# Statistics, scale and load order regrouped in a GroupNorm and depthwise convolution kernel on eight cores

## The chip, the cores and the metric

The kernel runs on all eight NeuronCores of one Trainium2 chip. Each core has TensorE (matmuls; its weight loads are counted apart), VectorE, ScalarE and GpSimd, and SyncE, which here only issues DMAs. Cores 0 to 3 are one die, cores 4 to 7 the other. The cores work on separate channels and never wait for one another. The metric is the device time of the slowest core in microseconds; the kernel before takes 197.29 us (median of 3 runs, 196.21 to 198.31).

## The reference

The input x is float32, [32 images, 384 channels, 56, 56]. It is group-normalised (32 groups of 12 channels, eps 1e-5, no scale or offset), and five depthwise convolutions of the result and a bias are added to x:

```python
def _L0_conv_ref(x, w77, b77, w53, b53, w35, b35, w7w, w7h, w5w, w5h):
    bias = (b77 + b53 + b35)[None, :, None, None]
    out = dwconv(x, w77, 3, 3) + dwconv(x, w53, 2, 1) + dwconv(x, w35, 1, 2) + dwconv(dwconv(x, w7w, 0, 3), w7h, 3, 0) + dwconv(dwconv(x, w5w, 0, 2), w5h, 2, 0) + bias
    return out

def _gn(v, G=32, eps=1e-5):
    B_, C_, H_, W_ = v.shape
    g = v.reshape(B_, G, C_ // G, H_, W_)
    m = jnp.mean(g, axis=(2, 3, 4), keepdims=True)
    s = jnp.var(g, axis=(2, 3, 4), keepdims=True)
    return ((g - m) / jnp.sqrt(s + eps)).reshape(v.shape)

x = x + _L0_conv_ref(_gn(x), ...)
```

## The kernel before, in words

**Tiling.** A core has 48 channels, 4 groups of 12. The 128 partitions are 32 images times 4 quarters (Q) of 14 rows. A group has 3 chunks (NCH) of 4 channels (CHUNK). x lies in a ring of three groups (XRING); a chunk is loaded by four DMAs and stored by four, one for each quarter. All taps are first folded into one 7x7 kernel; the convolution is done on TensorE as matmuls of transposed tiles against bands of taps (`band`, `rband`, bias rows), which are loaded again for every chunk.

**A step** of the main loop is one channel i of group g; each engine has its own program of such steps and waits for the others by semaphores:

- TensorE: nine transposes and one of the leftover columns (`zr`) for channel i+2 (L939, L936), then the convolution of channel i in two halves of the image, h = 1 first, then h = 0: matmuls with the high part xT (L972, L976), then with the low part xL (L985). Before half 1 it waits for `y_ready` of the channel before, before half 0 for `half_added` of the channel before, as each half has one PSUM bank. In one step of a group the small matmul `share_triples` (L994) stands in half 0 between the xT and the xL matmuls; it spreads the statistics of the next group over the partitions.
- ScalarE: `take_second_half` (y, L660) for channel i, `normalise` (z, L637) for channel i+4, `high` (xT, L645) for channel i+3, and at each chunk's start `rest_copy` (zr, L652) behind them.
- VectorE: `add_half` (L829, it waits for `half_done[0]`), `low` (xL, L821) for channel i+2, and pieces of the statistics of later groups (`statistics`, L776).
- GpSimd: the rest of z (L521), `rest_high` (zf, L529), the add of the second half (L574), `rest_low` (zr, L536), and the padding rows of the next group (`pads`, L504).

**Statistics and scale.** A group's statistics are 21 pieces (7 for each chunk, `bn_stats`); the first piece of a chunk waits for the chunk's load. `N_EARLY[g]` pieces of group g+2 are already done in group g, behind those of group g+1. `upto` spreads the pieces that are still due evenly over the steps up to `TRIPLE_AT[g]`, and the early ones evenly over the steps behind it. At the end of step `TRIPLE_AT` VectorE aggregates (L790) and forms `spread` (L792); at the start of step `SPREAD_AT`, once TensorE's shared sum is there, it forms the variance (L798, L800); ScalarE takes the root at the end of step `ROOT_AT` (L625), VectorE the reciprocal and the scale behind `low` in step `RECIP_AT` (L805 to L815), GpSimd the padding values in step `VALUES_AT` (L542) and the pads in the steps of `PAD_STEPS`. Group g+1's first z is taken in step 8 of group g, on ScalarE and on GpSimd, and needs the scale and the pads of its chunk.

**SyncE's turns.** After the first loads SyncE has one turn for each chunk: wait for `half_done[0]` of the chunk's last channel, issue the loads of the next group's bands into this chunk's place (L335, L350, L356), wait for the chunk's sums, store it (L364), wait until the store of the chunk before has landed, and load the chunk that is eight chunks on into its place (L380). Only the first four turns have such a load: the third chunk of group 2 and the three of group 3. All these DMAs lie in one queue.

Of the kernel before, what the change touches and what calls it, by code (L numbers as in the profile page):

```python
# [4 lines left out]
def bass_groupnorm_dwconv_kernel(nc: bass.Bass, x, weights, out):  # L5
# [9 lines left out]
    GROUPS = C // CG  # L15
    Q = P // B
# [29 lines left out]
    CHUNK = 4  # L46
    NCH = CG // CHUNK
# [18 lines left out]
    XRING = 3  # L66
    AHEAD = XRING * NCH - 1
# [14 lines left out]

    Q_FIRST = 2

    N_EARLY = [14, 14, 0, 0]

    TRIPLE_AT, SPREAD_AT, ROOT_AT, RECIP_AT, VALUES_AT = zip((5, 7, 7, 7, 7), (2, 4, 4, 5, 4), (2, 4, 4, 5, 4), (2, 4, 4, 5, 4))

    PAD_STEPS = [{7: [(0, 0), (0, 1)], 9: [(1, 0)], 10: [(1, 1)]}] + [{6: [(0, 0)], 7: [(0, 1)], 9: [(1, 0)], 10: [(1, 1)]}] * (GROUPS - 1)

    PAD_STEPS_LAST = {1: (2, 0), 2: (2, 1)}
    N_STAT_STEPS = 2
# [16 lines left out]
    with ctx:  # L109
# [81 lines left out]
        x_stored = [sem(f"x_stored{k}") for k in range(NCH)]  # L191
# [46 lines left out]
        def wait(eng, semaphore, value):  # L238

            if value > 0:  # L240
                eng.wait_ge(semaphore, value)

        def last_group(g):
            return g == GROUPS - 1

        def later(g, i, d):

            g2, i2 = g + (i + d) // CG, (i + d) % CG
            return g2, i2, g2 < GROUPS
# [121 lines left out]
        @block.sync  # L371
        def _(sp):
            def load(g, slot, k, q0=0, q1=Q):

                for q in range(q0, q1):
                    top, rows = x_rows(q)
                    at = (top - (q * ROWS - PAD)) * W
                    src = bass.AP(x.tensor, (g * CG + k * CHUNK) * H * W + top * W,
                                  [[C * H * W, B], [H * W, CHUNK], [1, rows * W]])
                    sp.dma_start(xin[q::Q, slot, k * CHUNK:(k + 1) * CHUNK, at:at + rows * W],  # L380
                                 src).then_inc(x_loaded[slot][k], 16)

            def load_own(i):

                sp.dma_start(xin[:, 0, i, HALO:HALO + PIX],
                             bass.AP(x.tensor, i * H * W, [[C * H * W, B], [PIX, Q], [1, PIX]])).then_inc(own_loaded[i], 16)

            def load_bands(k):

                load_band(sp, 0, k)  # L390
                load_bias(sp, 0, k)
                load_rest(sp, 0, k)

            for i in range(CG):
                load_own(i)

            sp.wait_ge(chcol_ready, 1)
            sp.dma_start(bass.AP(chan_dram.tensor, 0, [[CHUNK, NB], [1, CHUNK]]), chcol[:, :]).then_inc(chan_saved, 16)
            sp.wait_ge(slots_zeroed, 2)
            load(1, 1, 0, 0, Q_FIRST)  # L400
            wait_saved(sp)
            load_bands(0)
            sp.dma_start(chan[:, :], bass.AP(chan_dram.tensor, 0, [[0, P], [1, C]])).then_inc(chan_loaded, 16)

            for e in range(NCH, AHEAD):
                if e == 2 * NCH:
                    sp.wait_ge(slots_zeroed, 4)
                load(e // NCH, e // NCH, e % NCH, Q_FIRST if e == NCH else 0)
                if e - NCH + 1 < NCH:
                    load_bands(e - NCH + 1)  # L410

            def steps(g):
                for k in range(NCH):
                    if not last_group(g):
                        wait(sp, half_done[0], g * CG + (k + 1) * CHUNK)
                        load_band(sp, g + 1, k)
                        load_bias(sp, g + 1, k)
                        load_rest(sp, g + 1, k)

                    if last_group(g) and k == NCH - 1:  # L420
                        for i in range(k * CHUNK, CG - 1):
                            sp.wait_ge(sum_done, g * CG + i + 1)
                            store_channel(sp, g, i)
                        continue
                    wait(sp, sum_done, g * CG + (k + 1) * CHUNK)
                    store(sp, g, k)

                    ahead = k + AHEAD
                    g2, k2 = g + ahead // NCH, ahead % NCH
                    if g2 < GROUPS:  # L430

                        before = g if k else g - 1
                        wait(sp, x_stored[(k - 1) % NCH], (before + 1) * (16 * Q))
                        load(g2, g2 % XRING, k2)

            for g in range(GROUPS):
                steps(g)
            for k in range(NCH):
                last = CHUNK if k == NCH - 1 else Q
                sp.wait_ge(x_stored[k], ((GROUPS - 1) * Q + last) * 16)  # L440

        @block.gpsimd
        def _(pool):
# [118 lines left out]
            def steps(g):  # L562
                for i in range(CG):
# [17 lines left out]
                    if not last_group(g):  # L581
                        for k, side in PAD_STEPS[g].get(i, []):
                            pads(g + 1, k, side)
# [7 lines left out]
        def _(act):  # L591
# [35 lines left out]
            def normalise(g, i):  # L627

                n = g * CG + i
                if g > 0 and i == 0:  # L630
                    act.wait_ge(norm_ready, g + 1)
                wait_pads(act, g, i)
                if n in (2, 3):
                    act.wait_ge(tiles_transposed, n)
                else:
                    wait(act, transposed, n - 1)
                nc.scalar.activation(z_tiles(n, 0, NT_ACT), x_tiles(g % XRING, i, 0, NT_ACT), ACT.Identity,  # L637
                                     bias=norm[:, g % XRING, 1:2], scale=norm[:, g % XRING, 0:1]).then_inc(z_ready, 1)
# [8 lines left out]
            def rest_copy(g, k):  # L647

                chunk = g * NCH + k
                act.wait_ge(rest_step, 2 * chunk + 1)  # L650
                wait(act, transposed, (chunk - 1) * CHUNK)
                nc.scalar.activation(zr[:, chunk % 2, :, 0:2 * RP].rearrange("p i (a b) -> p i a b", b=RP),  # L652
                                     zf[:, :, :].unsqueeze(2).to_broadcast([P, CHUNK, 2, RP]), ACT.Copy).then_inc(rest_step, 1)
# [73 lines left out]
            def steps(g):  # L727
                for i in range(CG):
                    if 0 < g * CG + i < LAST:
                        take_second_half(g, i)  # L730
                    g2, i2, there = later(g, i, 4)
                    if there:
                        normalise(g2, i2)
                    g2, i2, there = later(g, i, 3)
                    if there:
                        high(g2, i2)
                    g2, i2, there = later(g, i, 4)
                    if there and i2 % CHUNK == 0:
                        rest_copy(g2, i2 // CHUNK)
                    if not last_group(g):  # L740
                        if i == ROOT_AT[g]:
                            standard_deviation(g + 1)
# [340 lines left out]
```

## Time and profile before

| | us |
|---|---|
| median of 3 runs | 197.29 |
| the profiled execution | 195.42 |
| its span on the slowest core, core 1 | 193.6 |
| TensorE busy | 166.9 |
| VectorE busy | 149.8 |
| ScalarE busy | 144.3 |
| GpSimd busy | 131.7 |

The span is from the first to the last instruction of the slowest core. Busy time is the union of an engine's instructions. In the timelines "idle before" is the time in which the engine stood still ahead of an instruction, and "<-" names what ended it. Instructions of one kind that follow each other are merged into one row with their count. The page divides the span into 40 slices of 4.84 us.

### The profile page before, as it was taken

How to read it: one execution, taken by the hardware profiler on the slowest of the kernel's cores; microseconds unless marked ns; L12 is line 12 of the kernel's file. 1: busy time of each engine (PE TensorE's matmuls, PEld its weight loads, DVE VectorE, ACT ScalarE, POOL GpSimd, SP SyncE). 2: the span in 40 equal slices, each digit the busy share in tenths (PEclk: the TensorE clock that was granted, in tenths of full speed). 3: DMA queues.
4: the chain of work that ended last, by engine and by line, in shares of the span. 5: the costliest groups of instructions: out<-in, count | busy, mean ns of one | idle time of the engine just before them, and what ended most of it. 6: DMA issues, size and time to landing. Idle time of an engine off the chain costs nothing.

```text
span 193.6 us, 5050 instructions; the slowest of 8 cores (188.1 to 193.6 us)
## 1 busy us (share of the span) xinstructions
PE 166.9 (86%) x1938; PEld 156.6 (81%) x1938; DVE 149.8 (77%) x251; ACT 144.3 (75%) x185; POOL 131.7 (68%) x174
## 2 busy tenths in 40 slices
PE   0197978795997989998489999999999999999991
PEld 0134677694996879998389999999999999999991
DVE  5787666984999999998197889999775665755752
ACT  7362199797295599998347898997989989899630
POOL 7897059480663789786174888696778978867441
PEclk9999999999699999999958999999999999999997
DMA  5999959999999999998899999882904619071385
GB/s 154 244 303 312 202 176 295 307 276 317 347 281 337 348 300 297 289 245 311 251 263 319 227 288 331 314 267 89 354 4 162 231 31 349 14 292 45 128 326 213
DMA packets 17445, 47.63 MB, mean 246 GB/s; under 512 B 2168, under 2 KB 4701, under 8 KB 17422
## 3 DMA queue, kind: packets, MB, share of 16 engines
q1 hardware_dynamic: 17166, 46.69, 76.5%
q10 hardware_dynamic: 256, 0.63, 0.8%
q8 instruction: 15, 0.25, 0.6%
q14 instruction: 8, 0.07, 0.1%
HBM read 27.84 MB, written 19.47 MB: 244 GB/s over the span
## 4 chain that ended last, share of the span: by engine, by line
PE 44%; SPq 28%; DMA 16%; DVE 5%; issue 2%; ACT 2%; ACTq 1%; DVEq 0%
PE cps L972 19%; PE tps L939 14%; DMA xin<-in_x_dram 13%; SPq L380 11%; PE cps L985 9%; SPq L364 7%; SPq L335 5%; DMA bias_strip<-bstrip 3%; SPq L356 2%; SPq L350 1%; DVE xL L821 1%; DVE xin L829 1%; DVE bns L776 1%; ACT bstrip L696 1%; ACT rstrip L688 1%
## 5 line engine op out<-in xcount | busy, mean ns | idle before, releaser
L972 PE MATMUL cps<-band,xT 122*128 122x168 f16 (+1 forms) x864 | 78.0, 235 | 8.7 <-DVE xin L829 7.9
L574 POOL TENSOR_TENSOR xin<-xin,y 128x490 f32<-128x490 f32 x47 | 53.5, 1138 | 39.0 <-DVE xin L829 39.0
L645 ACT ACTIVATE xT<-tps 120x1280 f16<-120x1280 f32 x47 | 58.1, 1237 | 22.2 <-PE tps L936 22.2
L972 PEld LDWEIGHTS cps<-band,xT 122*128 122x128 f16 x864 | 63.8, 98 | 10.4 <-DVE xin L829 8.8
L821 DVE TENSOR_TENSOR xL<-tps,xT 120x1152 f16<-120x1152 f32 x47 | 63.4, 1349 | 1.8 <-ACT xT L645 1.8
L939 PE MATMUL tps<-ident,z 128*120 128x128 f32 x432 | 56.7, 278 | 2.1 <-ACT z L637 1.2
L939 PEld LDWEIGHTS tps<-ident,z 128*120 128x120 f32 x432 | 48.2, 140 | 3.6 <-issue 3.1
L637 ACT ACTIVATE z<-xin,norm 128x720 f32<-128x720 f32 x48 | 47.7, 995 | 2.1 <-DVE norm L815 1.9
L985 PE MATMUL cps<-band,xL 122*128 122x168 f16 (+1 forms) x432 | 46.6, 235 | 0.0
L829 DVE SCALAR_TENSOR_TENSOR xin<-cps,chan,xin 128x378 f32<-128x378 f32 (+1 forms) x49 | 29.8, 607 | 21.5 <-PE cps L985 21.1
L776 DVE BATCH_NORM_STATS2 bns<-xin 128x6 f32<-128x448 f32 x63 | 35.6, 613 | 7.8 <-DMA xin<-in_x_dram 7.8
L985 PEld LDWEIGHTS cps<-band,xL 122*128 122x128 f16 x432 | 33.0, 99 | 0.2 <-DVE xL L888 0.2
L660 ACT ACTIVATE y<-cps,chan 128x490 f32<-128x490 f32 x47 | 31.3, 667 | 2.1 <-PE cps L985 2.1
L521 POOL TENSOR_SCALAR z<-xin,norm 128x360 f32<-128x360 f32 x48 | 30.9, 644 | 2.2 <-ACT xin L708 1.5
L504 POOL TENSOR_SCALAR xin<-xin,inside,norm 128x672 f32<-128x672 f32 (+1 forms) x22 | 19.3, 878 | 0.1
L1012 PE MATMUL tps<-xin,neighbour 128*128 128x504 f32 x16 | 10.1, 765 | 10.4 <-DMA xin<-in_x_dram 10.3
L1012 PEld LDWEIGHTS tps<-xin,neighbour 128*128 128x128 f32 x16 | 3.5, 246 | 15.5 <-issue 15.5
L783 DVE BATCH_NORM_STATS2 bns<-xin 128x6 f32<-128x392 f32 x24 | 12.5, 557 | 3.5 <-DMA xin<-in_x_dram 3.1
L936 PE MATMUL tps<-ident,zr 128*120 128x128 f16 x48 | 10.5, 223 | 1.3 <-POOL zr L536 1.3
L536 POOL TENSOR_TENSOR zr<-zf,zr 128x160 f16<-128x160 f32 x12 | 5.9, 490 | 8.3 <-ACT zr L652 8.2
L976 PE MATMUL cps<-rband,xT 120*128 120x112 f16 x48 | 10.3, 215 | 0.0
L936 PEld LDWEIGHTS tps<-ident,zr 128*120 128x120 f16 x48 | 6.4, 135 | 1.7 <-POOL zr L536 1.5
(82 smaller groups left out, 81.7 us busy)
## 6 DMA issues: line engine op xcount, KB each, us to landing
out_dram<-xin SPq DMA_DIRECT2D x47, 392.0 KB, 5.2
xin<-in_x_dram SPq DMA_DIRECT2D x18, 560.0 KB, 11.4
xin<-in_x_dram SPq DMA_DIRECT2D x18, 476.0 KB, 12.4
xin<-in_x_dram SPq DMA_DIRECT2D x12, 392.0 KB, 8.9
rband<-rest_strip SPq DMA_DIRECT2D x12, 105.0 KB
band<-taps_strip SPq DMA_DIRECT2D x18, 56.2 KB
band<-taps_strip SPq DMA_DIRECT2D x3, 315.0 KB
band<-taps_strip SPq DMA_DIRECT2D x18, 28.1 KB
```

The source lines that it names most:

```text
L380: sp.dma_start(xin[q::Q, slot, k * CHUNK:(k + 1) * CHUNK, at:at + rows * W], src).then_inc(x_loaded[slot][k], 16)
L521: nc.gpsimd.tensor_scalar(z_tiles(n, NT_ACT, NT), x_tiles(g % XRING, i, NT_ACT, NT), norm[:, g % XRING, 0:1], norm[:, g % XRING, 1:2], ALU ...
L574: nc.gpsimd.tensor_tensor(xs, xs, y[:, i % 2, :].rearrange("p (r w) -> p r w", w=WIDTHS[1]), ALU.add).then_inc(sum_done, 1)
L637: nc.scalar.activation(z_tiles(n, 0, NT_ACT), x_tiles(g % XRING, i, 0, NT_ACT), ACT.Identity, bias=norm[:, g % XRING, 1:2], scale=norm[:, ...
L645: nc.scalar.activation(xT[0:KP, i % 3, :], tps[0:KP, i % 2, 0:(NT + 1) * P], ACT.Copy).then_inc(hi_ready, 1)
L660: nc.scalar.activation(y[:, i % 2, :].rearrange("p (r w) -> p r w", w=WIDTHS[1]), c_half(1), ACT.Identity, scale=chan[:, n:n + 1]).then_in ...
L776: return nc.vector.bn_stats(bns[:, s, :], xin[:, g % XRING, k * CHUNK:(k + 1) * CHUNK, at:at + STAT])
L821: nc.vector.tensor_tensor(xL[0:KP, i % 3, :], tps[0:KP, i % 2, 0:NT * P], xT[0:KP, i % 3, 0:NT * P], ALU.subtract).then_inc(lo_ready, 1)
L829: nc.vector.scalar_tensor_tensor(out=xs, in0=c_half(h), scalar=chan[:, n:n + 1], in1=xs, op0=ALU.mult, op1=ALU.add).then_inc(half_added, 1)
L939: return nc.tensor.transpose(tps[0:KP, i % 2, t * P:(t + 1) * P], z[:, i % 2, t * KP:(t + 1) * KP], ident[:, :])
L972: nc.tensor.matmul(dst[:, :, col:col + cols], xT[0:KB, i % 3, t * P:(t + 1) * P], mats[part][:, :, off:off + cols], start=(t, part) == (sp ...
L985: last = nc.tensor.matmul(dst[:, :, col:col + cols], xL[0:KB, i % 3, t * P:(t + 1) * P], mats[0][:, :, off:off + cols], start=False, stop= ...
```

## The change

`N_EARLY` goes from 14, 14 to 9, 7 pieces. With 21 pieces a group this makes 21 due and 9 early in group 0, 12 due and 7 early in group 1, 14 due in group 2. The aggregate stands at step 6 in each group and the sum, root, reciprocal and padding values at step 7 (before: aggregate at 5 and the rest at 7 in group 0, aggregate at 2 and the rest at 4 and 5 in the others). The two pads of the next group's first chunk stand both in step 7. On ScalarE `rest_copy` comes ahead of `high`. In SyncE's turn the load of x, with its wait for the store of the turn before, comes behind the bands and ahead of the wait for the sums and the store. The line numbers behind L737 fall by one.

```diff
-    N_EARLY = [14, 14, 0, 0]
-
-    TRIPLE_AT, SPREAD_AT, ROOT_AT, RECIP_AT, VALUES_AT = zip((5, 7, 7, 7, 7), (2, 4, 4, 5, 4), (2, 4, 4, 5, 4), (2, 4, 4, 5, 4))
-
-    PAD_STEPS = [{7: [(0, 0), (0, 1)], 9: [(1, 0)], 10: [(1, 1)]}] + [{6: [(0, 0)], 7: [(0, 1)], 9: [(1, 0)], 10: [(1, 1)]}] * (GROUPS - 1)
+    N_EARLY = [9, 7, 0, 0]
+
+    TRIPLE_AT, SPREAD_AT, ROOT_AT, RECIP_AT, VALUES_AT = zip(*[(6, 7, 7, 7, 7)] * GROUPS)
+
+    PAD_STEPS = [{7: [(0, 0), (0, 1)], 9: [(1, 0)], 10: [(1, 1)]}] * GROUPS
...
+                    ahead = k + AHEAD
+                    g2, k2 = g + ahead // NCH, ahead % NCH
+                    if g2 < GROUPS:
+
+                        before = g if k else g - 1
+                        wait(sp, x_stored[(k - 1) % NCH], (before + 1) * (16 * Q))
+                        load(g2, g2 % XRING, k2)
+
...
                     wait(sp, sum_done, g * CG + (k + 1) * CHUNK)
                     store(sp, g, k)
-
-                    ahead = k + AHEAD
-                    g2, k2 = g + ahead // NCH, ahead % NCH
-                    if g2 < GROUPS:
-
-                        before = g if k else g - 1
-                        wait(sp, x_stored[(k - 1) % NCH], (before + 1) * (16 * Q))
-                        load(g2, g2 % XRING, k2)
...
                     if there:
                         normalise(g2, i2)
+                        if i2 % CHUNK == 0:
+                            rest_copy(g2, i2 // CHUNK)
                     g2, i2, there = later(g, i, 3)
                     if there:
                         high(g2, i2)
-                    g2, i2, there = later(g, i, 4)
-                    if there and i2 % CHUNK == 0:
-                        rest_copy(g2, i2 // CHUNK)
```

VectorE in group 1, from the pieces of step 2 to the variance, before. BN_STATS is one piece, BN_AGGR triple the aggregate, BN_AGGR mv the variance of the next group, the L829 the add with which a step starts:

```order
L776 BN_STATS bns<-xin 128x6 x3
L789 MEMSET pace 128x1
L790 BN_AGGR triple<-bns 128x2
L792 TENSOR_TENSOR spread<-quarter,triple 128x12
L829 SCALAR_TENSOR_TENSOR xin<-cps,chan,xin 128x14x27
L821 TENSOR_TENSOR xL<-tps,xT 120x1152
L776 BN_STATS bns<-xin 128x6
L797 MEMSET pace 128x1
L798 BN_AGGR mv<-cps 128x2
L800 TENSOR_SCALAR tmp<-mv 128x1
```

A whole step, 3, lies between the aggregate and the variance, and its one piece is the first of group 3. The same engine in group 1, from the pieces of step 6 on, in the change:

```order
L775 BN_STATS bns<-xin 128x6 x2
L788 MEMSET pace 128x1
L789 BN_AGGR triple<-bns 128x2
L791 TENSOR_TENSOR spread<-quarter,triple 128x12
L796 MEMSET pace 128x1
L797 BN_AGGR mv<-cps 128x2
L799 TENSOR_SCALAR tmp<-mv 128x1
L828 SCALAR_TENSOR_TENSOR xin<-cps,chan,xin 128x14x27
L820 TENSOR_TENSOR xL<-tps,xT 120x1152
L804 RECIPROCAL tmp<-root 128x1
```

Nothing is left between the spread and the variance, and between the two stands TensorE's shared sum; the first piece of group 3 comes behind the scale, in step 7.

SyncE's queue in its first turn, between the bands of one chunk (L350, L356) and those of the next (L335):

```order
 L350 DMA band<-bias_strip 2x1344
 L356 DMA rband<-rest_strip 120x448
-L364 DMA out_dram<-xin 32x4x784 x4
 L380 DMA xin<-in_x_dram 32x4x952
 L380 DMA xin<-in_x_dram 32x4x1120 x2
 L380 DMA xin<-in_x_dram 32x4x952
+L364 DMA out_dram<-xin 32x4x784 x4
 L335 DMA band<-taps_strip 30x1x480
```

The four stores (out_dram) stood ahead of the chunk's four loads and now stand behind them, and the same in the next three turns.

## Rows read from the trace of the kernel before

**Rows 1.** The page, 40 slices of core 1: clock in tenths, DMA busy in tenths.
```profile
PEclk9999999999699999999958999999999999999997
DMA  5999959999999999998899999882904619071385
```

**Rows 2.** The list of cores: span and mean granted TensorE clock.
```profile
core 1: 193.6 us, clock 0.968
core 2: 192.5 us, clock 0.982
core 7: 190.9 us, clock 0.978
```

**Rows 3.** Timeline of SyncE, core 1: start, duration, line, DMA, count.
```profile
54.06 6.26 SPq L364 DMA_DIRECT2D out_dram<-xin  x4
75.41 3.73 SPq L380 DMA_DIRECT2D xin<-in_x_dram  x4
87.76 4.78 SPq L364 DMA_DIRECT2D out_dram<-xin  x4
```

**Rows 4.** Timeline of VectorE, core 1: start, duration, line, instruction, count, idle before.
```profile
46.39 1.68 DVE L776 BATCH_NORM_STATS2 bns<-xin 128x6 f32<-128x448 f32 x3 [3.42 <-DMA xin<-in_x_dram]
79.62 0.59 DVE L829 SCALAR_TENSOR_TENSOR xin<-cps,chan,xin 128x378 f32<-128x378 f32 x1
95.90 0.63 DVE L776 BATCH_NORM_STATS2 bns<-xin 128x6 f32<-128x448 f32 x1 [4.41 <-DMA xin<-in_x_dram]
127.94 0.61 DVE L829 SCALAR_TENSOR_TENSOR xin<-cps,chan,xin 128x378 f32<-128x378 f32 x1
129.73 1.67 DVE L776 BATCH_NORM_STATS2 bns<-xin 128x6 f32<-128x448 f32 x3
132.20 0.17 DVE L792 TENSOR_TENSOR spread<-quarter,triple 128x12 f32<-128x12 f32 x1
158.43 0.61 DVE L829 SCALAR_TENSOR_TENSOR xin<-cps,chan,xin 128x378 f32<-128x378 f32 x1 [1.11 <-PE cps L985]
```

**Rows 5.** Timeline of TensorE, core 1, in the same columns.
```profile
48.64 1.26 PE L972 MATMUL cps<-band,xT 122*128 122x140 f16 x8 [2.62 <-DVE xin L829]
97.43 1.25 PE L972 MATMUL cps<-band,xT 122*128 122x140 f16 x8 [3.45 <-DVE xin L829]
103.00 0.72 PE L972 MATMUL cps<-band,xT 122*128 122x140 f16 x8
124.75 1.15 PE L939 MATMUL tps<-ident,z 128*120 128x128 f32 x9
127.46 0.44 PE L985 MATMUL cps<-band,xL 122*128 122x140 f16 x4
127.73 1.15 PE L939 MATMUL tps<-ident,z 128*120 128x128 f32 x9
```

**Rows 6.** Landing of core 1's stores issued from 54.1, then loads issued from 75.4.
```profile
DMA to landing us min/median/max: 10.9/12.7/12.9
DMA to landing us min/median/max: 8.7/11.4/18.4
```

**Rows 7.** Timelines of VectorE, GpSimd and ScalarE in group 0's steps 7 and 8, core 1.
```profile
62.95 0.21 DVE L798 BATCH_NORM_AGGREGATE mv<-cps 128x2 f32<-128x12 f32 x1
65.32 1.80 POOL L504 TENSOR_SCALAR xin<-xin,inside,norm 128x672 f32<-128x672 f32 x2
67.90 0.63 POOL L529 TENSOR_SCALAR zf<-xin,norm 128x160 f32<-128x160 f32 x1
67.20 1.00 ACT L637 ACTIVATE z<-xin,norm 128x720 f32<-128x720 f32 x1 [1.94 <-DVE norm L815]
69.58 0.66 ACT L660 ACTIVATE y<-cps,chan 128x490 f32<-128x490 f32 x1
```

**Rows 8.** Timeline of VectorE, core 7, group 0, step 4.
```profile
57.14 1.68 DVE L776 BATCH_NORM_STATS2 bns<-xin 128x6 f32<-128x448 f32 x3 [2.49 <-DMA xin<-in_x_dram]
```

**Rows 9.** Timeline of TensorE, core 7, group 0.
```profile
49.56 0.73 PE L972 MATMUL cps<-band,xT 122*128 122x140 f16 x8 [1.52 <-DVE xin L829]
```

## The prediction

> **What bounds the kernel now.** Read the page first. The span is 193.6 us and the profiled execution took 195.42 us; the DMA row stands at 9 or 8 in nearly every slice up to two thirds of the span, and the clock row has two dents, in slice 11 and in slices 21 and 22 [rows 1]. The list of cores comes next: the slowest is core 1 with 193.6 us, yet core 7, which I come back to, needs 190.9 [rows 2]. So part of the slowest core's time is not work that every core has.
>
> The timelines of core 1 show three regimes. From group 2's start on TensorE sets the pace: its transposes start at 124.75 and again at 127.73, 2.99 us for a channel [rows 5]. In group 0 VectorE sets it: a step of its loop costs 1.79 for the add and the low part (127.94 to 129.73) and 0.53 for each statistics piece (three took 1.67), so 2.9 us with two pieces, 3.4 with three, 3.9 with four, and the aggregate with the spread adds 1.0, up to 132.37 [rows 4]. In between sits one stall: at 95.90 VectorE starts the first piece of group 3 after 4.41 us idle, waiting for a load of x [rows 4]. TensorE waits 3.45 us behind it for the add and then works at half speed: eight L972 matmuls take 1.25 us at 97.43 where they take 0.72 at 103.00 [rows 5]. In the clock row that is the second dent [rows 1], the lower of TensorE's two levels (1.2 instead of 2.4 GHz).
>
> That load was issued last of four from 75.41 on and landed 8.7 to 18.4 us later [rows 3, 6]. SyncE issues it behind a store; the one of the turn before, four DMAs, took it 6.26 us from 54.06 on [rows 3].
>
> **The change, part by part.**
>
> *The group 3 pieces of group 1 start at step 7, not 3.* Group 1 now has 12 pieces of its own group to do in steps 0 to 6 and 7 of group 3 in steps 7 to 11. Step 7 falls near 100 us, after the landing at 95.9 as it stands, so the stall goes: 4.4 us of VectorE on core 1, and the half-speed stretch. That stretch ran from 97.43 to 103.00 for what takes 3.0 us warm, 2.5 us. What is late next is group 2's and 3's later loads, below.
>
> *Five pieces leave group 0.* The first load wait stays: piece 7 waits in step 2 till 46.39 [rows 4], as loads before 54 us are unchanged. Behind it stand two pieces instead of three: the next add comes at 46.39 + 1.07 = 47.5. Steps 3, 4 and 5 with three pieces each: step 6 starts at 57.55. It holds three pieces and the aggregate: by the row of group 2, add at 127.94 to spread ended at 132.37 [rows 4], this is 4.4 us, so the spread is there at 61.95.
>
> *The aggregate stands right before the step that uses it.* This is the price. TensorE takes the shared sum (L994) in the convolution of step 7, between its xT and xL matmuls. With the aggregate at step 5 (group 0) or 2 (others; sum at step 4) a whole step lay between. Where TensorE paces, one step has its transposes at 124.75, VectorE's add for the channel before at 124.95 (a pace ahead of 127.94) and the L985 behind the place of the sum at 127.46: the place is 2.5 us behind the add [rows 4, 5]. The spread comes 4.43 - 0.53 (two pieces instead of three) = 3.9 us behind it. TensorE waits 1.4 us, in groups 1 and 2. Bounds: nothing, if VectorE ran a step ahead (it hardly can, each add waits for its own channel; a gain has no source, since nothing there gets shorter), and 2.0 us, if it comes a piece late. In group 0 VectorE is late itself, and what is added is its wait of 0.5 us for the sum and the four matmuls behind it: its variance starts at 62.45, against 62.95 before [rows 7].
>
> *The scale's chain fills steps 7 and 8.* Groups 1 and 2 now take the form group 0 has: variance at 62.95, two pads on GpSimd from 65.32 to 67.12, then ScalarE's z of the next group at 67.20, and the y behind it starts at 69.58 [rows 7]. That y (0.67 long) ends 7.3 us after the variance. Convolution of step 10 must wait for it before it overwrites its bank, and at TensorE's pace it would start at 6.8: transposes of 1.0 us and two channels of 2.99 behind the variance, less 0.2 for the signal. So 0.5 us is lost, and the third edit on ScalarE adds 0.35 to 0.5: rest_copy now stands ahead of high, and here it waits for GpSimd's zf, started at 67.90 and 0.63 long [rows 7], while ScalarE's z ends at 68.1. I take 1.0 us for both, bounds 0.3 and 1.3. In the other chunks rest_copy takes the place of ScalarE's 0.3 us wait for the transposes and costs nothing; a gain of GpSimd's idle time there lies beside TensorE's work.
>
> *Group 2 gets seven pieces more*, two a step in steps 0 to 6: 2.9 us under a pace of 2.99, hidden, with 0.1 us to spare.
>
> *Loads ahead of stores.* Four loads of a chunk are moved, each of four DMAs, ahead of four store DMAs. A load goes out some 4 to 6 us earlier. But its wait for the store of the turn before now has only the band loads between (4 us), and a store lands 10.9 to 12.9 us after its issue [rows 6]. SyncE will wait there for up to 8 us, the store behind it goes out late, and a turn stays about as long as now (two from 54.06 to 87.76 [rows 3]). I cost it at nothing: the cover is 12 channels between a band's load and its use, the loads' is some 10 us or more once group 3's pieces are needed from 100 us on. The Trainium skill, page "DMA: Bandwidth & Descriptors", section "Queues, rings and completion order", says that an engine takes its descriptors in ring order and that a DMA's semaphore lands only after the engine's earlier writes; by it a store put behind a load of its turn lands later by the load's time. What that would do here is the last rival.
>
> **The sum.** Variance at 62.45. From there to the first add of group 1 it was 79.62 - 62.95 = 16.7 [rows 4, 7]; three pieces fewer make 15.1 for VectorE, TensorE needs 15.8 with the waits above: 78.3, against 79.62. Two groups at 12 x 2.99 are 71.8, two times 1.4 + 1.0 make 4.8, and the last group from its first add (158.43) to the end of the span is 35.2 [rows 4]. Core 1: 78.3 + 71.8 + 4.8 + 35.2 = 190.1, which is 3.5 under its 193.6. Of the 6.9 us that stall and clock cost, and 1.3 in group 0, 4.8 are paid back, less the 0.6 the old aggregates cost.
>
> But the time is that of the slowest core, and core 7 did not have the stall: its late load came earlier, and made it wait at 57.14 for piece 14 [rows 8]. That wait stays. It now stands before the last piece of step 4: add at 57.7, step 6 at 61.1, variance at 66.0, group 1 at 81.8, end at 81.8 + 111.8 = 193.6, where it had 190.9 [rows 2]. So the slowest core would be core 7 at 193.6 instead of core 1 at 193.6, and the profiled execution comes out level at 195.4. The median of the runs shown, 197.29, lies 1.9 above it. I take part of that for a later landing of group 3's load, which the change makes harmless, and forecast 196.3 for the median, its own range 195.3 to 199.3, with a chance of 0.42. About 1% is what a measurement of this kernel can tell from no change.
>
> **Rivals.**
> *Faster: the slowest core of an ordinary run is one that waits for group 3's load.* For it: most cores have that wait, core 1's row standing for them [rows 4], and core 2, next in span [rows 2], is one of them. Against: core 7. Then the gain is core 1's 3.5 us, 193.8; if the two new waits are at their lower bounds too, 192.5. Chance 0.34.
>
> *Slower: TensorE's clock falls in the new wait of step 7.* Place: the shared sum in groups 1 and 2. The wait is 1.4 us; on core 1 the clock fell after a wait of 2.62 us before the matmuls at 48.64 (they took 1.26) [rows 5] and after 3.45. A wait of 1.52 us on core 7, at 49.56, left the same eight at 0.73 [rows 9]. The price by the two stretches is 1.5 to 2.5 us each, so 3 to 5 for both groups, and one core of eight is enough: 199.3 to 201.3. It decides from a wait of about 2 us. The Trainium skill, page "TensorE: Matmul & The Clock Gate", section "Part 1: The HAM clock gate", calls the slow clock the default that activity lifts; the trace agrees in that both dents follow waits. Chance 0.15.
>
> *Slower: SyncE's turns run late.* By the ring order and the 10.9 to 12.9 us of a store, each turn waits for the last store, and the bands of group 2's first chunk, issued now behind the store of 87.76 and its load [rows 3], go out at 100 to 105. TensorE wants them at about 114. If they land later than that, each us is lost, up to some 3: 199.5. It decides from a landing 10 us after issue. Chance 0.09.
>
> **How the numbers follow.** Faster by over 1% (under 195.3): 0.34. Within 1%: 0.42. Slower: 0.15 + 0.09 = 0.24. The range goes from 192.5, the lower bounds in the faster case, to 199.8, which takes in the lower half of both slower ones.
>
> **What would show it.** In the timeline of the changed kernel: no wait of VectorE for x after 60 us; TensorE idle 1.4 us before L993 (L994 before) in groups 1 and 2, released by the spread; a wait for ScalarE's y before the convolution of step 10; first add of group 1 near 78 us on a core like core 1. A variance in group 0 later than 62.5, bands awaited by TensorE, or a clock dent behind 90 us would prove a step wrong. A slowest core near 190 would show that the late early load was an accident of one core.

## The result and the profile after

The changed kernel takes 201.39 us (median of 4 runs, 200.06 to 202.37) where the kernel before took 196.75 beside it (4 runs, 194.57 to 198.31). The ratio is 1.0271, with an interval of 1.0213 to 1.0329: it is slower. The forecast of 196.3 us and its range up to 199.8 both missed. The profiled execution took 201.66 us. Here and below a median is of all runs of a kernel, while a ratio and its interval leave out the runs that fell in the chip's second, slower state.

The page of the changed kernel, its slowest core (4), in 40 slices of 5.0 us, to be read against [rows 1]:

```profile
span 199.8 us, 5050 instructions; the slowest of 8 cores (188.7 to 199.8 us)
PEclk9999999999998799999999999966999999999999
DMA  5899979999999982899489659999954607262285
```

Both dents of the clock row stand elsewhere than before: one in slices 13 and 14 (60 to 70 us) and one in slices 27 and 28 (130 to 140 us). The list of cores, which answers to [rows 2]:

```profile
core 0: 198.9 us, clock 0.974
core 1: 196.7 us, clock 0.991
core 3: 188.7 us, clock 0.985
core 4: 199.8 us, clock 0.974
core 5: 196.0 us, clock 0.972
core 7: 190.4 us, clock 0.991
```

Cores 3 and 7 are about as quick as they were before (188.6 and 190.9 us), while 0 and 4 need 8.5 to 11.1 us more than these two. TensorE's timeline on core 4 shows both dents (start, duration, line, instruction, count, idle before):

```profile
62.36 0.39 PE L993 MATMUL cps<-spread,same 128*128 128x12 f32 x2 [2.92 <-DVE spread L791]
62.89 1.44 PE L938 MATMUL tps<-ident,z 128*120 128x128 f32 x9
64.22 1.56 PE L971 MATMUL cps<-band,xT 122*128 122x168 f16 x10
...
101.55 0.39 PE L993 MATMUL cps<-spread,same 128*128 128x12 f32 x2 [1.29 <-DVE spread L791]
103.11 0.87 PE L971 MATMUL cps<-band,xT 122*128 122x168 f16 x10
...
133.11 1.54 PE L971 MATMUL cps<-band,xT 122*128 122x168 f16 x10 [4.80 <-DMA rband<-rest_strip]
136.82 2.07 PE L938 MATMUL tps<-ident,z 128*120 128x128 f32 x9
138.78 0.87 PE L971 MATMUL cps<-band,xT 122*128 122x168 f16 x10
```

At 62.36 and at 101.55 TensorE waits for the aggregate, the second time for about as long as the prediction has it, the first time for much longer. The row at 133.11 is the loss: ten matmuls that wait 4.80 us for the bands of the second chunk of group 2 and then take 1.54 us where they take 0.87 at 138.78. VectorE's timeline on the same core has the echo:

```profile
79.67 0.61 DVE L828 SCALAR_TENSOR_TENSOR xin<-cps,chan,xin 128x378 f32<-128x378 f32 x1
...
137.06 0.61 DVE L828 SCALAR_TENSOR_TENSOR xin<-cps,chan,xin 128x378 f32<-128x378 f32 x1 [6.82 <-PE cps L984]
```

Why are the bands late? SyncE's waits on core 4 (engine, line, what it waited for, us in all, times, longest) and its timeline:

```profile
SPq L380 <- DMA out_dram<-xin: 23.6, 3, 8.7
```

```profile
65.38 4.34 SPq L335 DMA_DIRECT2D band<-taps_strip  x4
70.84 0.72 SPq L356 DMA_DIRECT2D rband<-rest_strip  x1
78.74 2.67 SPq L380 DMA_DIRECT2D xin<-in_x_dram  x4
81.46 2.79 SPq L364 DMA_DIRECT2D out_dram<-xin  x4
84.30 3.48 SPq L335 DMA_DIRECT2D band<-taps_strip  x4
...
96.39 2.82 SPq L380 DMA_DIRECT2D xin<-in_x_dram  x4
99.25 2.83 SPq L364 DMA_DIRECT2D out_dram<-xin  x4
102.12 3.05 SPq L335 DMA_DIRECT2D band<-taps_strip  x4
...
114.70 3.21 SPq L380 DMA_DIRECT2D xin<-in_x_dram  x4
117.95 2.85 SPq L364 DMA_DIRECT2D out_dram<-xin  x4
120.85 3.15 SPq L335 DMA_DIRECT2D band<-taps_strip  x4
124.94 0.67 SPq L356 DMA_DIRECT2D rband<-rest_strip  x1
```

From load to load it is 17.7 and 18.3 us (78.74, 96.39, 114.70). TensorE needs 4 x 2.99 = 12.0 us for a chunk, so SyncE falls back by some 6 us a turn. The lag can be read directly. SyncE may load bands as soon as TensorE has done the convolution (first bank) of the last channel of the chunk that lies in their place, and VectorE's add of that channel waits for the same signal. Of group 1's second chunk, whose bands make room for group 2's second chunk, it is this row of core 4:

```profile
102.60 0.60 DVE L828 SCALAR_TENSOR_TENSOR xin<-cps,chan,xin 128x378 f32<-128x378 f32 x1
```

These adds start at 63.41, 76.68, 88.63 and 102.60 us, and the bands go out at 65.38, 84.30, 102.12 and 120.85: 2.0, 7.6, 13.5 and 18.3 us behind. The same view of the kernel before, core 1, has the bands of the same chunk 12.7 us earlier, and turns of 12.3 us:

```profile
92.58 3.27 SPq L380 DMA_DIRECT2D xin<-in_x_dram  x4
104.86 3.25 SPq L380 DMA_DIRECT2D xin<-in_x_dram  x4
108.16 3.03 SPq L335 DMA_DIRECT2D band<-taps_strip  x4
```

And this is how long the stores took from issue to landing: of the changed kernel's core 4 those issued from 99.25 on, then of the kernel before, core 1, those issued at 87.76 and those issued at 99.89:

```profile
DMA to landing us min/median/max: 10.7/12.1/13.3
```

```profile
DMA to landing us min/median/max: 4.4/5.3/11.1
```

```profile
DMA to landing us min/median/max: 9.0/10.3/11.1
```

The 5.3 us is the exception. The other stores of that core landed after a median of 12.7 (issued at 54.06), 10.6 (67.39) and 10.1 us (112.13), those of the changed kernel's core 4 after 10.9, 11.7, 12.1 and 11.4 us. So a store lands only a little later than before. What is new is that SyncE comes to the wait for it once it has issued the bands, some 4 us after the last of the four store DMAs, where it came a whole turn later.

A turn has become a closed loop: load (2.8 us to issue), store (2.8), then some 4 us of band issues, and 7 to 9 us more until the store has landed, with nothing else that SyncE may do. By then the queue has run empty. The DMA row and the traffic of just this turn on core 4, from 96.39 to 114.70 us (40 slices of 0.46 us) start nearly idle, with 1003, and run down to 4321:

```profile
DMA  1003679899989997879899999999899989864321
DMA packets 1461, 4.08 MB, mean 223 GB/s; under 512 B 169, under 2 KB 432, under 8 KB 1458
```

The load's four DMAs are 2.07 MB and the store's 1.57, so nearly all of the 4.08 MB has to pass before the store has landed and the next turn may begin. On the page the slice from 95 to 100 us stands at 4 for the same reason.

Whether a core pays depends on a few us. The last band load (L356) of that chunk was issued at 121.56, 122.24, 122.77 and 124.94 us on cores 0, 1, 5 and 4, and each of these waited (4.53, 3.95, 2.39 and 4.80 us). It was issued at 116.21, 118.09, 119.17 and 120.75 on cores 7, 3, 6 and 2, and none of these waited.

### The profile page after: what moved, and what is told of

The parts are those of the page before. It is cut to its first block and busy times, and to the rows that moved or that the text cites. A ratio compares the mean times of both kernels' runs of the same rounds, so it can differ in the third digit from the quotient of the medians.

```text
span 199.8 us, 5050 instructions; the slowest of 8 cores (188.7 to 199.8 us)
## 1 busy us (share of the span) xinstructions
PE 166.3 (83%) x1938; PEld 156.8 (78%) x1938; DVE 152.8 (76%) x251; ACT 144.1 (72%) x185; POOL 131.9 (66%) x174
## 5 line engine op out<-in xcount | busy, mean ns | idle before, releaser
L971 PE MATMUL cps<-band,xT 122*128 122x168 f16 (+1 forms) x864 | 78.5, 236 | 9.2 <-DMA rband<-rest_strip 4.8
L971 PEld LDWEIGHTS cps<-band,xT 122*128 122x128 f16 x864 | 64.4, 99 | 10.9 <-DMA rband<-rest_strip 5.0
L938 PE MATMUL tps<-ident,z 128*120 128x128 f32 x432 | 56.1, 276 | 2.7 <-DVE xL L820 1.4
L938 PEld LDWEIGHTS tps<-ident,z 128*120 128x120 f32 x432 | 47.7, 139 | 3.8 <-issue 3.8
L775 DVE BATCH_NORM_STATS2 bns<-xin 128x6 f32<-128x448 f32 x63 | 36.1, 613 | 2.9 <-DMA xin<-in_x_dram 2.9
L1011 PE MATMUL tps<-xin,neighbour 128*128 128x504 f32 x16 | 9.4, 719 | 12.0 <-DMA xin<-in_x_dram 12.0
L619 ACT ACTIVATE xin<-tps 128x504 f32<-128x504 f32 x4 | 2.1, 588 | 8.6 <-PE tps L1011 8.6
L652 ACT ACTIVATE zr<-zf 128x320 f16<-128x320 f32 x12 | 5.6, 470 | 3.6 <-POOL zf L529 3.3
```

The costliest lines, as they stand in the source:

```text
L775: return nc.vector.bn_stats(bns[:, s, :], xin[:, g % XRING, k * CHUNK:(k + 1) * CHUNK, at:at + STAT])
L938: return nc.tensor.transpose(tps[0:KP, i % 2, t * P:(t + 1) * P], z[:, i % 2, t * KP:(t + 1) * KP], ident[:, :])
L971: nc.tensor.matmul(dst[:, :, col:col + cols], xT[0:KB, i % 3, t * P:(t + 1) * P], mats[part][:, :, off:off + cols], start=(t, part) == (sp ...
```

## The experiments

Theory at the start: SyncE's late turns cost the time. Rivals: the statistics and their wait for the sum cost it (with the clock), or ScalarE's new order does. Every run is set beside the kernel before on the same chip; that kernel's median is given each time, since it differs by up to 1.5% between chips and sets of runs.

**The parts alone.** The first kernel is the changed one with the order of SyncE's turn as before:

```diff
-                        wait(sp, x_stored[(k - 1) % NCH], (before + 1) * (16 * Q))
-                        load(g2, g2 % XRING, k2)
...
                     wait(sp, sum_done, g * CG + (k + 1) * CHUNK)
                     store(sp, g, k)
+                        wait(sp, x_stored[(k - 1) % NCH], (before + 1) * (16 * Q))
+                        load(g2, g2 % XRING, k2)
```

> The changed kernel with SyncE's turn put back to the old order (store, then the load with its wait). Statistics, scale chain and rest_copy stay as changed. Theory T (SyncE's turns): the loss is the wait of 7 to 9 us for a store that the load now has in each of three turns, which makes the bands of group 2's second chunk land at 133 us, 4.8 us late. Without it TensorE waits for no bands, the slowest core ends near 194 us and the time is about 195 us, 0.99 to 1.00 of the kernel before. Rival S (the shared sum): the loss is the wait for the spread in step 7 (2.9 + 1.3 + 1.3 us) and the half-speed stretch behind its first; both stay, so the time stays at 200 us or above.

Measured: 197.78 against 198.77, ratio 0.9883 (0.9824 to 0.9942). With the store back in front all the loss is gone.

The kernel before with only this move:

> The kernel before with only the load put ahead of the store in SyncE's turn. Theory T: SyncE waits 7 to 9 us for a store in three turns here too, but TensorE comes to group 2's second chunk only at about 134 us, since the stall for group 3's load still stands ahead of it (shorter, as that load lands some 4 us earlier), so little or nothing is waited for bands: 194 to 198 us. If the new order costs by itself, through the DMA queue and whatever the statistics do, it is 200 us or more. Rival S expects no loss from this edit: at most 196.8 us.

Measured: 199.66 (196.47 to 201.03) against 198.77; the times are too scattered for a ratio, so they do not show whether the move alone costs anything. Its trace shows longer waits all the same: with 14 early pieces it is VectorE that meets the late turns, at the last load of group 3. VectorE of this kernel, core 2, in group 2:

```profile
126.99 1.15 DVE L776 BATCH_NORM_STATS2 bns<-xin 128x6 f32<-128x448 f32 x2 [7.41 <-DMA xin<-in_x_dram]
```

Cores 1, 3 and 6 wait 4.84, 5.69 and 7.58 us there, where the longest such wait of the kernel before is 2.04 us, on core 3. So the load, which the move was to bring earlier, comes later too (issued at 114.74 us on core 2, before at 105.45).

The kernel before with only the tables (`N_EARLY`, `TRIPLE_AT` and its row, `PAD_STEPS`):

> The kernel before with only the tables changed: early pieces 9 and 7, aggregate at step 6, sum and scale at step 7, both pads at step 7; rest_copy and SyncE's turn as before. Theory T: no wait for bands, about 195 us as in the run with store first. Rival S: 200 us or more. The difference to the run with store first is what rest_copy ahead of high does: I expect under 0.5 us.

Measured: 197.68 against 198.77, ratio 0.9922 (0.9878 to 0.9966). The statistics cost nothing on balance, they gain a little.

The kernel before with only `rest_copy` ahead of `high`:

> The kernel before with only rest_copy put ahead of high on ScalarE. Both theories: within 1 us of the kernel before (196.8), TensorE's one wait of 1.27 us for zr near 38 us gone, its place taken by the longer wait of VectorE for the load at 46 us.

Measured: 197.48 against 198.77, ratio 0.9968 (0.9929 to 1.0008): no difference. ScalarE now waits ahead of zr for GpSimd's zf (6.6 us in seven times on core 1, before none) and less for the transposes (14.3 us instead of 22.2). On TensorE a wait of 1.27 us for zr near 39 us has become one of 0.94 for y, and one of 0.40 us for y near 73 us is new.

So the loss needs the move of the load. What in it does?

**Which piece of the move.** First the wait for the store where the change put it, with the load's DMAs behind the store:

```diff
                         wait(sp, x_stored[(k - 1) % NCH], (before + 1) * (16 * Q))
-                        load(g2, g2 % XRING, k2)
...
                     store(sp, g, k)
+                    if g2 < GROUPS:
+                        load(g2, g2 % XRING, k2)
```

> The changed kernel with the wait for the store of the turn before where the change put it (behind the bands, ahead of this turn's store), but the load's four DMAs behind the store as before. Tells apart the place of the wait from the order in the queue. If it is the order in the queue (a store behind a load lands 10 to 13 us after its issue and is then waited for), the awaited store has landed when SyncE comes to the wait, SyncE loses under 2 us a turn, and the time is that of store first, 0.98 to 1.00 of the kernel before. If it is the place of the wait, SyncE waits as in the changed kernel, 15 us and more in three turns, and the time is 1.02 or above.

Measured: 197.97 (194.71 to 210.46, 5 runs) against 195.79, no ratio. The profiled execution took 195.22 us, with cores from 190.3 to 193.4 us. Its waits of SyncE on the slowest core, 1 (6.2 to 9.4 us on the others):

```profile
SPq L364 <- DMA out_dram<-xin: 6.9, 3, 3.0
```

The wait is there, 6.9 us in three turns instead of 23.6, and no core waits for bands or for x behind 95 us. That is 5.6 us less a turn, and two things shorten it: the issue of the load, some 3.3 us, now passes between the store and the wait, and the stores land sooner (medians of 8.0 to 9.9 us in the four turns on core 1, where the changed kernel's core 4 has 10.9 to 12.1). The turns take 12.2 and 13.7 us (stores at 73.27, 85.50 and 99.21). So the place of the wait alone makes a smaller part of the long turn, and the load ahead of the store the larger one. The times of this kernel leave a small loss open.

The load ahead in the first turn only (`if g2 < GROUPS and g * NCH + k == 0` ahead, `> 0` behind the store):

> The changed kernel with the load ahead of the store only in the first turn, whose load waits for no store; the three turns with a wait have the old order. The loss needs the waits of the later turns, so this one should be as fast as store first, 0.98 to 1.00 of the kernel before. If 1.57 MB of load ahead of the first store are enough to delay the rest, it is over 1.01.

(A load is 2.07 MB; 1.57 MB is the size of a store.)

Measured: 196.44 against 195.79, ratio 1.0020 (0.9981 to 1.0059). SyncE's waits, and the bands of group 2's second chunk on core 2:

```profile
SPq L380 <- DMA out_dram<-xin: 5.4, 1, 5.4
```

```profile
105.86 7.58 SPq L335 DMA_DIRECT2D band<-taps_strip  x4
```

One wait, and SyncE has caught up by then. The other way round, the load ahead in turns 2 to 4 only:

> The changed kernel with the load ahead of the store only in the second to fourth turn, whose loads wait for a store; the first turn has the old order. The counterpart of the run with the first turn only. The second turn's wait is shorter (the store it waits for is ahead of the first load), the third's and fourth's stay 7 to 9 us. If two long waits are enough, 1.01 to 1.02 of the kernel before; if all three are needed, 1.00 or less.

Measured: 195.74 against 196.0, ratio 1.0001 (0.9957 to 1.0045). The same two views, core 0:

```profile
SPq L380 <- DMA out_dram<-xin: 15.1, 3, 7.1
```

```profile
115.56 3.37 SPq L335 DMA_DIRECT2D band<-taps_strip  x4
```

The bands go out 5.3 us before those of the changed kernel's core 4, and TensorE waits at most 0.72 us for them, on three cores. The turns are hardly shorter (on core 2 the loads go out at 71.82, 92.15 and 109.70 us), but they start some 7 us sooner. Neither half of the move costs anything by itself that these times show; the lag is the sum over the turns, and only the full one is longer than the cover.

**The wait for the shared sum.** The gap of a whole step between aggregate and sum, put back in every group, with the store in front:

```diff
-    TRIPLE_AT, SPREAD_AT, ROOT_AT, RECIP_AT, VALUES_AT = zip(*[(6, 7, 7, 7, 7)] * GROUPS)
+    TRIPLE_AT, SPREAD_AT, ROOT_AT, RECIP_AT, VALUES_AT = zip(*[(5, 7, 7, 7, 7)] * GROUPS)
```

> The changed kernel with the store first again in SyncE's turn and the aggregate at step 5 instead of 6 in all groups, so that a step lies between it and the shared sum. The wait of TensorE for the spread (2.9 us in group 0 with a half-speed channel behind it, 1.3 us in groups 1 and 2) should go. If these waits add up on the path, the kernel is 3 to 5 us faster than the run with store first: 0.965 to 0.975 of the kernel before. If they lie beside VectorE's own work (pieces and aggregate cost VectorE the same wherever they stand), group 0 gives nothing and groups 1 and 2 at most 2.6 us: 0.975 to 0.985.

Measured: 192.58 against 195.79, ratio 0.9854 (0.9793 to 0.9914): faster than the kernel before, with all cores between 188.2 and 189.6 us.

The same with the load in front, which asks whether the late bands are hidden or made by the statistics:

> The changed kernel with the aggregate at step 5 (the wait for the spread gone) and the load still ahead of the store. If SyncE's turns are the loss, the 3 to 4 us that the gap saved on the road to group 2 are lost again: the turns are set by DMAs, TensorE comes to the late bands or VectorE to the late load earlier and waits longer, 197 to 201 us, 1.00 to 1.02 of the kernel before. If both costs add up independently, it is as much faster than the changed kernel as the gap was with the store first, 0.985 + 0.035 = about 1.01 to 1.015, with waits for bands of 4 to 5 us as now.

Measured: 199.96 against 196.0, ratio 1.0185 (1.0122 to 1.0249). All eight cores now wait for the bands, 2.1 to 5.8 us; TensorE of core 0:

```profile
133.10 1.54 PE L971 MATMUL cps<-band,xT 122*128 122x168 f16 x10 [5.83 <-DMA rband<-rest_strip]
```

The quicker the engines, the more of them reach the bands too early. On cores 0, 1, 4 and 5, which waited in the changed kernel too, the bands land at 133.1, 128.9, 132.5 and 128.3 us, there at 132.1, 131.0, 133.1 and 130.4: 0.9 us earlier on average, where TensorE comes to them 1.3 us earlier. The changed kernel itself, beside it on the same chip:

> The changed kernel once more, unaltered, as the measure for the two runs above on the same chip: 1.02 to 1.03 of the kernel before, with the bands of group 2's second chunk awaited on some of its cores and none on others.

Measured: 201.80 against 196.0, ratio 1.0197 (1.0105 to 1.0289). In its profiled execution six of the eight cores wait for the bands, 1.7 to 5.9 us. With the load in front the gap thus changes nothing that the intervals can tell (1.0185 and 1.0197), while with the store in front it gives 1.8%, as the next runs show. This is what a bound set by SyncE looks like: what the engines save is waited for at the bands.

Then four kernels on one chip in 5 rounds, with the kernel before at 196.17 us. The store-first kernel again:

> The run with store first once more, as the measure for the next three on one chip: 0.985 to 0.995 of the kernel before, with TensorE's waits for the spread of 2.9 us (group 0) and 1.3 us (groups 1 and 2).

Measured: 196.60, ratio 0.9996 (0.9956 to 1.0036); on the other chip it was 0.9883, from two runs only. Both are far from the changed kernel's 1.02 and 1.03. TensorE's wait for the sum in group 0 is 2.93 us on core 0:

```profile
62.23 0.39 PE L993 MATMUL cps<-spread,same 128*128 128x12 f32 x2 [2.93 <-DVE spread L791]
```

The gap in group 0 only:

> Store first, and the aggregate at step 5 in group 0 only; groups 1 and 2 keep it at step 6. If the 2.9 us wait in group 0 and the half-speed channel behind it lie on the path, 1 to 2 us less than store first. If VectorE's own work covers them (the pieces are the same), no difference.

Measured: 195.08, ratio 0.9925 (0.9889 to 0.9961).

The gap in all groups:

> Store first and the aggregate at step 5 in all groups. Against the run with the gap in group 0 only it saves the two waits of 1.3 us: 2.0 to 2.6 us less, if TensorE sets the pace there as the trace says, and 0.97 to 0.985 of the kernel before.

Measured: 192.78, ratio 0.9812 (0.9765 to 0.9859). TensorE of core 1, group 0, at the sum, now without a wait:

```profile
60.20 0.33 PE L993 MATMUL cps<-spread,same 128*128 128x12 f32 x2
```

From one kernel to the next the medians fall by 1.5 and 2.3 us. The second is about two waits of 1.29 us. The first is less than the 2.9 us of TensorE's wait: with the gap TensorE waits for VectorE's adds instead, on most cores 1.18 us near 60 us and 0.79 near 68. The intervals of store first and of the gap in group 0 touch, so the size of the first is uncertain.

Last, the whole chain one step earlier in groups 1 and 2, with the gap:

```diff
-    N_EARLY = [9, 7, 0, 0]
-    TRIPLE_AT, SPREAD_AT, ROOT_AT, RECIP_AT, VALUES_AT = zip(*[(6, 7, 7, 7, 7)] * GROUPS)
+    N_EARLY = [9, 9, 0, 0]
+    TRIPLE_AT, SPREAD_AT, ROOT_AT, RECIP_AT, VALUES_AT = zip((5, 7, 7, 7, 7), *[(4, 6, 6, 6, 6)] * (GROUPS - 1))
```

(and the pads of the first chunk in steps 6 and 7 there, the store in front).

> As the run with the gap, but in groups 1 and 2 the aggregate at step 4, sum, root, reciprocal and padding values at step 6, one pad at 6 and one at 7, with 9 and 9 early pieces. The wait of TensorE for y in step 10 (0.54 us) should go as well, since z in step 8 has its scale a step earlier: up to 1.1 us less than the run with the gap. Against it: the first piece of group 3 comes at step 5, near 93 us, and may wait for its load as in the kernel before (0 to 4 us on single cores), and 2.4 pieces a step are 0.1 us over TensorE's pace. I expect 0.965 to 0.985.

Measured: 191.16 against 195.79, ratio 0.9781 (0.9725 to 0.9837), beside the plain gap's 192.58 on the same chip. Again, beside the gap's 192.78:

> The version with everything a step earlier in groups 1 and 2, against the one with the gap on the same chip: up to 1 us less, 0.965 to 0.98 of the kernel before.

Measured: 193.75, ratio 0.9841 (0.9781 to 0.9900). The two measurements disagree on which of the two is faster, so no difference is shown. With `rest_copy` behind `high` again:

> The run with everything a step earlier (store first, aggregate at 4, sum and scale at 6 in groups 1 and 2, 9 and 9 early pieces), with rest_copy behind high again as in the kernel before. By the trace of that run TensorE waits 0.2 us for y in step 10 of the early groups, and 0.8 and 0.9 us near 33 and 39 us, where the kernel before had 1.27 for zr. If the place of rest_copy matters, 0.5 to 1 us either way; I expect no difference that can be measured, 0.97 to 0.985.

Measured: 193.65 against 196.0, ratio 0.9856 (0.9784 to 0.9927): its interval overlaps that of its two neighbours, so ScalarE's order has no effect that these runs can tell.

The best kernel is then the changed one with two things put back, the store ahead of the load and the step between aggregate and sum: 192.8 us, 1.9% under the kernel before, and by the two ratios of the changed kernel (1.0197 and 1.0271) 3.8 to 4.5% under that.

## Why the prediction was wrong

**The step that failed** is "Loads ahead of stores": "a turn stays about as long as now. I cost it at nothing". The prediction had the parts of it: the wait of up to 8 us (measured 7.9 on average and 8.7 at most on core 4), the landing of 10.9 to 12.9 us (10.7 to 13.3), the bands of group 2's first chunk at 100 to 105 (102.12). But it compared only that one turn with TensorE's demand. The wait returns in each turn, and a turn of 18 us under a demand of one in 12 falls back by 6 us each time: the first chunk's bands are still in time, the second's are not. The measure of a turn taken from [rows 3] hid this: 54.06 to 87.76 are two turns of 16.9 us in group 0, where VectorE makes the pace. The turns from 92.58 on take 12.3 us, and that is what the new turn had to be set against.

The cover was taken too large as well, "12 channels between a band's load and its use". SyncE loads the bands of chunk k of the next group after the last channel of this group's chunk k, so two chunks, 8 channels, lie between. On core 4 it is 25.7 us, from 102.60 to 128.31, where TensorE starts to wait. The lag of 18.3 us, 4.1 to the issue of the last band load (124.94) and 8.2 to its landing make 30.5, and 30.5 - 25.7 is the wait of 4.8. Twelve channels, 35.9 us, would have covered it.

**The rival** "SyncE's turns run late" had the right mechanism and the wrong place and weight: 0.09, the first chunk instead of the second, up to 3 us instead of what core 4 shows. There it is 4.80 us of wait, and 2.7 us for the channel behind at half speed (convolution and transposes took 3.71 and 1.96 us, and 1.95 and 1.04 otherwise), 7.5 us in all. From the first add of group 1, at 79.67, core 4 needs 120.1 us to its end where the prediction had 111.8 for this stretch: the 8.3 us are nearly all here. The Trainium skill, page "DMA: Bandwidth & Descriptors", section "Queues, rings and completion order", was quoted for the order in the ring, by which a store lands later when a load goes before it. The runs agree in the direction: with the load's DMAs behind the store and the wait where the change has it, SyncE waited 6.9 us in three turns instead of 23.6. Of these 5.6 us a turn the earlier landing is some 2.5, though, and the issue of the load between store and wait the rest.

**The wait for the sum in groups 1 and 2** was put at 1.4 us; measured 1.28 or 1.29 on every core in both groups. The clock did not fall there, so the rival that said so is out. Its bound, "from a wait of about 2 us", is no safe one, though: it looked only at the eight matmuls right behind a wait. On core 0 of the kernel before a wait of 1.59 us at 96.59 was followed by eight at full speed (0.73) and then ten at 99.71 that took 1.56 us. Putting the gap back gave 2.3 us.

**In group 0** the term was mis-sized. The prediction took 0.5 us, TensorE waited 2.92. It counted from VectorE's side, where the sum only delays the variance (63.09 against a forecast of 62.45). On TensorE the sum stands in the middle of a convolution: the matmuls behind it, the transposes and the next add follow it, and the next channel ran at the lower of the clock's two levels on core 4 (the ten L971 at 64.22 took 1.56 us). The first add of group 1 came at 79.67, not 78.3. On core 1, which waited 2.93 us, the clock did not fall, and that add came at 78.44. The lost time here is about the 1.5 us that the gap gave back.

**The stall at group 3's load** went as forecast: VectorE waits for no load of x behind 60 us, and the half-speed stretch of [rows 5] behind it is gone. That gain is real, but it paid for the waits at the sum and no more: tables alone and with ScalarE's order came out between 0.988 and 1.000, which fits the forecast of a level sum for these parts.

**Core 7** was forecast to set the end at 193.6 us. It took 190.4: its early load came in time (three pieces at 54.47 without a wait). That was luck of this execution: with the tables alone VectorE waits 2.3 to 3.4 us for the load near 58 us on cores 3, 5, 6 and 7, like the 2.49 us of [rows 8]. Nothing hangs on it in the result, as the slowest cores are those with late bands.

**ScalarE's part** was put at 1.0 us a group, 0.5 for the y and 0.5 for rest_copy. The wait for y in step 10 came in group 2 only, 0.53 or 0.54 us, and it is rest_copy's: with the tables alone changed no core has it. In group 1 TensorE waits for VectorE there instead, 0.2 and 0.34 us, with either order. From one shared sum to the next, groups 1 to 2, the changed kernel's core 7 takes 38.66 us (99.71 to 138.37), 2.8 over twelve channels of 2.99 where the prediction had 2.4; core 1 with the tables alone takes 38.43 (101.83 to 140.26). In the times the order of ScalarE made no difference.

**The sum** reaches 3.5 us of gain by its end points. The sentence behind it, which rebuilds this from 6.9, 1.3, 4.8 and 0.6, does not come out: whichever way the 0.6 is taken, it gives 2.8 or 4.0.

## What to carry to other kernels

When a queue's issuer must wait in each turn for what it issued in the turn before, add up the turn as a closed loop (issues, landing, wait) and set it against the time in which the consumers use one turn up; take that pace from the stretch in which the transfers are wanted. If the loop is longer, the lag grows with every turn and shows where the cover ends, perhaps three turns on and on some cores only. Between two DMAs of one queue, issue first the one that somebody will wait for to go on, here the store; and leave a step of work between a result and an engine that needs it in the middle of its own stream.

## What was not expected of the hardware

Putting the store ahead of the load of its own turn is no promise of an early landing. In the kernel before, the stores of 87.76 took 5.3 us (median) and those issued a turn later, at 99.89, 10.3: the load of the turn before, out since 92.58, had gone in front of them. That what is still in the queue sets the landing, whoever put it there, fits these rows; no run tests it by itself. The changed kernel, although its queue runs empty once in a turn, does not get its stores down faster, as each begins with its own 2.07 MB in front.

Waits of similar length left TensorE's clock in different states. After 2.92 us at the sum the next ten L971 ran at 1.56 us on core 4 of the changed kernel. After 3.95 us, core 1 ran them at 0.88 and only the eight behind them slowly:

```profile
131.01 0.88 PE L971 MATMUL cps<-band,xT 122*128 122x168 f16 x10 [3.95 <-DMA rband<-rest_strip]
132.19 1.28 PE L971 MATMUL cps<-band,xT 122*128 122x140 f16 x8
```

On core 6 of the kernel with the gap and the load in front, 2.14 us left it at full speed altogether (0.88, then 0.72). The waits of 1.28 and 1.29 us at the sum were never followed by the lower level, in any profiled kernel. The Trainium skill, page "TensorE: Matmul & The Clock Gate", section "Part 1: The HAM clock gate", says that activity lifts the clock; these rows agree in so far as only waits come before each fall, but the length of a wait does not tell by itself whether the clock falls.
